# Eight-stage transformer kernel: earlier output products, norm tails placed under the last groups, projections stored over two queues

### What does this kernel compute?

```python
def reference(...):
    x = L0_attn_a_x
    x = x + _L0_attn_a_ref(_layernorm(x), ...)   # 16 heads, rotary part, low-rank projections
    x = x + _L0_ffn_ref(_layernorm(x), ...)      # silu(gate) * up, then down
    x = x + _L0_attn_b_ref(_layernorm(x), ...)   # 16 query heads, one shared key and value
    x = x + _L0_ffn_ref(_layernorm(x), ...)
    x = x + _L1_attn_a_ref(_layernorm(x), ...)   # linear recurrence
    x = x + _L1_ffn_ref(_layernorm(x), ...)      # 16 experts
    x = x + _L1_attn_b_ref(_layernorm(x), ...)   # delta rule
    x = x + _L1_ffn_ref(_layernorm(x), ...)
    return x

def _L0_attn_a_ref(x, W_DQ, W_UQ, W_QR, W_DKV, W_UK, W_UV, W_KR, W_O):
    c_q = x @ W_DQ
    Qc = (c_q @ W_UQ).reshape(B, S, N_HEADS, D_H).transpose(0, 2, 1, 3)
    Qr = rope((c_q @ W_QR).reshape(B, S, N_HEADS, D_HR).transpose(0, 2, 1, 3))
    c_kv = x @ W_DKV
    Kc = (c_kv @ W_UK).reshape(B, S, N_HEADS, D_H).transpose(0, 2, 1, 3)
    Kr = broadcast(rope((x @ W_KR)[:, None, :, :]))
    V = (c_kv @ W_UV).reshape(B, S, N_HEADS, D_H).transpose(0, 2, 1, 3)
    ...
    return attn @ W_O
```

### Which lines change?

In `project_a` the output buffers go from two to four; ScalarE instead of SyncE issues the store of `outk`, right after it has made it; GpSimd clears `Q` and `K` in this stage, and ScalarE issues the loads of the first two head groups after groups 5 and 6, so that `attend` begins with them in place. In `project_out` the product of a group follows one step behind its heads instead of two, and additions, statistics, square root, centring and copies move up by one group; the last group is centred on VectorE. In `gated_mlp` the batches of the norm change from 4, 3 and 1 groups to 4, 2 and 2; GpSimd centres groups 4 and 5 too. In `experts` ScalarE does all the centring inside the loop, in halves, and the tail of groups 4 to 6 moves into the last group's steps; a square-root table is loaded right after the loop.

```diff
 
 EACH = [(g, g + 1) for g in range(NG)]
 LATE = [(0, NG // 2), (NG // 2, NG - 1), (NG - 1, NG)]
+THIRDS = [(0, NG // 2), (NG // 2, NG - 2), (NG - 2, NG)]
...
 
-    def centre_act(self, act, g, prepared):
+    def centre_act(self, act, g, prepared, some=range(GT)):
         act.wait_ge(self.s_shifts, prepared)
         if g >= 2:
             act.wait_ge(self.s_turn, g - 1)
-        for i in range(GT):
+        for i in some:
             t = g * GT + i
             act.activation(self.xn[:, g % 2, i, :], self.X[:, self.tile(g, i), :], ACT.Identity, bias=self.shifts[:, t:t + 1],
...
-        tail = NormTail(st, X, XnT, C, 2, LATE)
...
                 act.activation(act_g[:, n % 2, :], gate[:, n % 2, :], ACT.Silu).then_inc(s_silu, 1)
                 if n == ROOT_AT:
                     tail.root(act, 0)
+                if n == N - 3:
+                    tail.root(act, 1)
                 if ROOT_AT + 4 <= n < ROOT_AT + 4 + NG // 2:
                     tail.out(act, n - ROOT_AT - 4)
-            tail.root(act, 1)
-            tail.centre_act(act, NG // 2 + 1, 1)
             tail.out(act, NG // 2)
+            tail.out(act, NG // 2 + 1)
             tail.root(act, 2)
-            for g in range(NG // 2 + 1, NG):
-                tail.out(act, g)
+            tail.centre_act(act, NG - 2, 1)
+            tail.out(act, NG - 2)
+            tail.out(act, NG - 1)
 
         @block.gpsimd
         def _(pool):
-            for g in range(NG // 2):
+            for g in range(NG - 2):
                 tail.centre(pool, g)
 
...
                 if c == 2 and g:
                     dve.wait_ge(s_res, g)
                     tail.stats(dve, g - 1)
-                    if g - 1 in (NG // 2 - 1, NG - 2):
+                    if g - 1 in (NG // 2 - 1, NG - 3):
                         tail.shift(dve, 0 if g == NG // 2 else 1)
                 if n == ROOT_AT + 1:
                     tail.invert(dve, 0)
-            tail.invert(dve, 1)
-            tail.prepare(dve, 1)
-            tail.centre(dve, NG // 2)
+                if n == N - 2:
+                    tail.invert(dve, 1)
             add(NG - 1)
             dve.wait_ge(s_res, NG)
             tail.stats(dve, NG - 1)
             tail.shift(dve, 2)
-            tail.centre(dve, NG - 2)
             tail.invert(dve, 2)
+            tail.prepare(dve, 2)
             tail.centre(dve, NG - 1)
...
-def project_a(nc, name, XnT, C, W, scratch, V):
+def project_a(nc, name, XnT, C, W, scratch, V, Q, K, load):
...
-        outk = st.sb("outk", [P, 2, GW])
+        RING = 4
+        outq = st.sb("outq", [P, RING, GW])
+        outk = st.sb("outk", [P, RING, GW])
         turned = st.sb("turned", [NTURN, 2, 2, GW])
-        outr = st.sb("outr", [NTURN, 2, GW])
+        outr = st.sb("outr", [NTURN, RING, GW])
...
             for k, n in enumerate(("turn_c", "turn_s")):
                 sp.dma_start(tab[:, k, :], W[n]).then_inc(s_tab, 16)
             for g in range(NG):
-                b, u = g // 2, g % 2
-                cols = slice(u * GW, (u + 1) * GW)
+                b, u = g // 2, g % RING
+                cols = slice(g % 2 * GW, (g % 2 + 1) * GW)
                 sp.wait_ge(s_outq, g + 1)
                 sp.dma_start(scratch.q[b, :, 0:DH, cols], outq[:, u, :]).then_inc(s_sent[u], 16)
-                sp.wait_ge(s_outk, g + 1)
-                sp.dma_start(scratch.k[b, :, 0:DH, cols], outk[:, u, :]).then_inc(s_sent[u], 16)
                 sp.wait_ge(s_outr, g + 1)
                 sp.dma_start(scratch.q[b, :, DH:ROWS_A, cols], outr[0:H * DR, u, :]).then_inc(s_sent[u], 16)
                 keys = outr[H * DR:NTURN, u, :].rearrange("e (a t) -> e a t", a=1).to_broadcast([DR, H, GW])
                 sp.dma_start(scratch.k[b, :, DH:ROWS_A, cols].rearrange("h e t -> e h t"), keys).then_inc(s_sent[u], 16)
-            for u in range(2):
-                sp.wait_ge(s_sent[u], 16 * NSEND * (NG // 2))
+            for u in range(RING):
+                sp.wait_ge(s_sent[u], 16 * NSEND * (NG // RING))
...
             for g in range(NG):
-                u = g % 2
-                if g >= 2:
-                    pool.wait_ge(s_sent[u], 16 * NSEND * (g // 2))
+                u = g % RING
+                if g >= RING:
+                    pool.wait_ge(s_sent[u], 16 * NSEND * (g // RING))
                 pool.wait_ge(s_turned, 2 * g + 2)
-                pool.tensor_tensor(outr[:, u, :], turned[:, u, 0, :], turned[:, u, 1, :], ALU.add).then_inc(s_outr, 1)
+                pool.tensor_tensor(outr[:, u, :], turned[:, g % 2, 0, :], turned[:, g % 2, 1, :],
+                                   ALU.add).then_inc(s_outr, 1)
+                if g == 0:
+                    pool.memset(Q[:, :, :], 0.0).then_inc(s_zero, 1)
+                if g == 1:
+                    pool.memset(K[:, :, :], 0.0).then_inc(s_zero, 1)
...
             for g in range(NG):
-                u = g % 2
-                if g >= 2:
-                    act.wait_ge(s_sent[u], 16 * NSEND * (g // 2))
+                b, u = g // 2, g % RING
+                cols = slice(g % 2 * GW, (g % 2 + 1) * GW)
+                if g >= RING:
+                    act.wait_ge(s_sent[u], 16 * NSEND * (g // RING))
                 act.wait_ge(s_q, g + 1)
                 act.copy(outq[:, u, :], p_q[:, :]).then_inc(s_outq, 1)
                 act.wait_ge(s_k, g + 1)
                 act.copy(outk[:, u, :], p_k[:, :]).then_inc(s_outk, 1)
+                act.wait_ge(s_outk, g + 1)
+                act.dma_start(scratch.k[b, :, 0:DH, cols], outk[:, u, :]).then_inc(s_sent[u], 16)
+                if g in (RING + 1, RING + 2):
+                    act.wait_ge(s_zero, 2)
+                    it = g - RING - 1
+                    load(act, Q, K, it, it, s_load)
+            act.wait_ge(s_load, 16 * 2 * 8)
...
-def attend(nc, name, V, OT, C, scale, load, nload):
+def attend(nc, name, V, OT, C, scale, load, nload, Q, K):
 
 
     with Stage(nc, name) as st:
-        Q = st.sb("Q", [P, 2, S])
-        K = st.sb("K", [P, 2, S])
...
-        s_zero = st.sem("zero")
...
-            sp.wait_ge(s_zero, 2)
-            load(sp, Q, K, 0, 0, s_load[0])
-            load(sp, Q, K, 1, 1, s_load[1])
+            for u in range(2):
+                sp.sem_inc(s_load[u], 16 * nload)
             with sp.Fori(1, LAST + 1) as r:
...
-            pool.memset(Q[:, :, :], 0.0).then_inc(s_zero, 1)
...
-            dve.memset(K[:, :, :], 0.0).then_inc(s_zero, 1)
...
-                    if i == 3 and 2 <= g < NG + 2:
-                        if g == 2:
+                    if i == 3 and 1 <= g <= NG:
+                        if g == 1:
                             pe.wait_ge(s_w, 16)
-                        product(g - 2)
+                        product(g - 1)
...
                 if g >= 2:
                     act.wait_ge(s_y, g - 1)
                 act.copy(headsT[:, g % 2, :, :], p_t[:, :, :]).then_inc(s_copy, 1)
+                if g >= 3:
+                    tail.centre_act(act, g - 3, g - 2)
+                if g >= 2:
+                    tail.root(act, g - 2)
                 if g >= 4:
-                    tail.centre_act(act, g - 4, g - 3)
-                if g >= 3:
-                    tail.root(act, g - 3)
-                if g >= 5:
-                    tail.out(act, g - 5)
+                    tail.out(act, g - 4)
+            tail.centre_act(act, NG - 3, NG - 2)
+            tail.root(act, NG - 2)
+            tail.out(act, NG - 4)
+            tail.centre_act(act, NG - 2, NG - 1)
+            tail.root(act, NG - 1)
             for g in range(NG - 3, NG):
-                tail.centre_act(act, g - 1, g)
-                tail.root(act, g)
-                tail.out(act, g - 2)
-            tail.centre_act(act, NG - 1, NG)
-            for g in range(NG - 2, NG):
                 tail.out(act, g)
...
                 if t + 1 < NT:
                     invert(t + 1)
                 divide(t)
+                if t % GT == 1 and t // GT >= 2:
+                    add(t // GT - 2)
+                if t % GT == 3 and t // GT >= 2:
+                    dve.wait_ge(s_res, t // GT - 1)
+                    tail.stats(dve, t // GT - 2)
+                    tail.shift(dve, t // GT - 2)
                 if t % GT == 1 and t // GT >= 3:
-                    add(t // GT - 3)
-                if t % GT == 3 and t // GT >= 3:
-                    dve.wait_ge(s_res, t // GT - 2)
-                    tail.stats(dve, t // GT - 3)
-                    tail.shift(dve, t // GT - 3)
-                if t % GT == 1 and t // GT >= 4:
-                    tail.invert(dve, t // GT - 4)
-                    tail.prepare(dve, t // GT - 4)
-            for g in range(NG - 3, NG):
+                    tail.invert(dve, t // GT - 3)
+                    tail.prepare(dve, t // GT - 3)
+            for g in range(NG - 2, NG):
                 add(g)
                 tail.invert(dve, g - 1)
                 tail.prepare(dve, g - 1)
                 tail.stats(dve, g)
```

(61 more changed lines are left out.)

### What does the profiler show before the change?

The page is one execution under the profiler, slowest core; times in us unless marked ns, Lnnn a source line. Parts: engine busy times, 40 slices in busy tenths (PEclk is TensorE's granted clock), DMA queues, the critical chain, the costliest instruction groups (busy, mean ns, idle before and its releaser), DMA issues. The chain is left out here.

```text
span 2281.9 us, 44153 instructions
## 1 busy us (share of the span) xinstructions
PE 1954.2 (86%) x15798; PEld 1230.3 (54%) x15798; DVE 1477.7 (65%) x3295; ACT 1016.6 (45%) x1401; POOL 515.7 (23%) x474
## 2 busy tenths in 40 slices
PE   5489989869669999999997877999768797769998
PEld 3244344355324444444445555767548797657776
DVE  4267777754367888888824457877646472557777
ACT  2188888842404665555664342333340201333333
POOL 0100000002300000000000204677561303216666
PEclk9799999989858999999998978999879999969999
DMA  4400000000233233332200010000000004100000
GB/s 105 95 15 21 19 16 21 8 3 0 70 50 46 48 46 53 53 48 46 40 3 1 5 36 1 1 1 1 11 1 1 1 0 139 46 1 10 10 10 10
DMA packets 68773, 62.25 MB, mean 27 GB/s; under 512 B 12908, under 2 KB 51836, under 8 KB 68612
## 3 DMA queue, kind: packets, MB, share of 16 engines
q1 hardware_dynamic: 66848, 60.61, 12.8%
q10 hardware_dynamic: 1812, 0.18, 0.1%
HBM read 37.56 MB, written 12.71 MB: 22 GB/s over the span
## 5 line engine op out<-in xcount | busy, mean ns | idle before, releaser
L1862 POOL TENSOR_TENSOR X<-X,moe_part 128x512 f32<-128x512 f32 x256 | 325.0, 1270 | 208.0 <-DVE moe_part L1817 206.4
L1301 ACT ACTIVATE attn2s_Pr<-attn2s_scores 128x1024 f32<-128x1024 f32 x288 | 282.4, 1022 | 178.5 <-PE attn2s_scores L1189 121.0
L1730 PEld LDWEIGHTS moe_y<-experts_w2T,moe_glu 128*128 128x128 f32 x2048 | 268.0, 192 | 121.5 <-issue 119.0
L1343 DVE TENSOR_REDUCE attn2s_top<-attn2s_rows 128x1 f32<-128x512 f32 (+3 forms) x640 | 298.3, 525 | 54.4 <-PE attn2s_rows L1208 52.9
L733 ACT ACTIVATE attn0s_Pr<-attn0s_scores 128x1024 f32<-128x1024 f32 x288 | 279.3, 1022 | 64.8 <-PE attn0s_scores L667 64.8
L1721 PE MATMUL moe_h<-XnT,experts_w1T 128*128 128x512 f32 x512 | 266.5, 603 | 22.7 <-PEq L54 22.7
L1787 ACT ACTIVATE moe_glu<-moe_limited 128x512 f32<-128x512 f32 x256 | 160.7, 629 | 265.7 <-DVE moe_limited L1808 265.7
L1730 PE MATMUL moe_y<-experts_w2T,moe_glu 128*128 128x128 f32 x2048 | 269.3, 275 | 0.5 <-ACT moe_glu L1787 0.5
L1808 DVE TENSOR_SCALAR moe_limited<-moe_h,experts_b 128x512 f32<-128x512 f32 x256 | 192.1, 750 | 70.5 <-PE moe_h L1721 69.5
L667 PE MATMUL attn0s_scores<-attn0s_Q,attn0s_K 32*128 32x128 f32 (+3 forms) x2304 | 168.8, 408 | 58.0 <-ACT attn0s_Pr L733 23.5
L1817 DVE TENSOR_TENSOR moe_part<-moe_y,routes 128x512 f32<-128x512 f32 x256 | 176.9, 691 | 34.2 <-PE moe_y L1730 1.7
(11 more groups left out here) (367 smaller groups left out, 2901.7 us busy)
## 6 DMA issues: line engine op xcount, KB each, us to landing
attn2s_Qm<-attn_qc SPq DMA_DIRECT2D x144, 64.0 KB
attn2s_Q<-attn_qc SPq DMA_DIRECT2D x144, 64.0 KB
attn0s_K<-attn_k SPq DMA_DIRECT2D x64, 48.0 KB
attn0s_Q<-attn_q SPq DMA_DIRECT2D x64, 48.0 KB
attn_qc<-attn2p_parts SPq DMA_DIRECT2D x8, 384.0 KB
attn2s_Km<-attn_kc SPq DMA_DIRECT2D x144, 16.0 KB
attn2s_K<-attn_kc SPq DMA_DIRECT2D x144, 16.0 KB
X<-in_L_attn_a_x_dram SPq DMA_DIRECT2D x8, 256.0 KB, 5.3
```

Source lines behind the costliest of these rows:

```text
L1301: act.activation(Pr[:, (NB * u + i) % NPR, 2 * h:2 * h + 2, :], scores[:, h, :, :], ACT.Exp, scale=scale).then_inc(s_exp, 1)
L1343: ins = dve.reduce_max(top[:, j, qb, kb // 4 + 1:kb // 4 + 2], rows[:, c % NR, at:end], AX_X)
L1730: mm = pe.matmul(y[:, n % RING, i, :], glu[:, n % RING, i * P:(i + 1) * P], EX.w2T[:, e, :], start=True, stop=True)
L1862: pool.tensor_tensor(xt, xt, part[:, n % RING, :, :], ALU.add).then_inc(s_sum, 1)
```

### How long did it take before?

| what | value |
|---|---|
| time, median of 3 runs | 2284.79 us (2284.23 to 2286.53) |
| profiled execution: its own time, span | 2283.66 us, 2281.9 us |
| TensorE busy, share of the span | 1954.2 us, 86% |
| VectorE, ScalarE, GpSimd busy | 65%, 45%, 23% |
| first weight load of `project_a`, first scores of `attend` | 29.47 us, 108.66 us |
| first `project_out`: last `headsT` copy, last `XnT` copy | 496.98 us, 510.34 us (0.58 long) |
| first `gated_mlp`: last product of the loop ends, last `XnT` copy | 581.72 us, 587.00 us (0.59 long) |
| first `experts`: last addition to `X` ends, last `XnT` copy | 1635.14 us, 1642.50 us (0.58 long) |

### What happened to the run time?

The kernel now needs 0.75% less time.

The changed kernel took 2267.64 us (2265.73 to 2268.07) against 2284.51 us in the same comparison: ratio 0.9925, 95% interval 0.9908 to 0.9942, so 17 us less. The span of the profiled execution went from 2281.9 to 2265.8 us.

| stretch | before, us | after, us | difference |
|---|---|---|---|
| start to the first scores of the first attention | 108.66 | 108.23 | -0.4 |
| first attention, to its output projection | 350.06 | 350.53 | +0.5 |
| first output projection | 53.52 | 43.79 | -9.7 |
| first MLP | 75.35 | 78.72 | +3.4 |
| second attention with its own projections (not edited) | 591.29 | 590.56 | -0.7 |

The account below looks back on a forecast made before the run. The prediction saw the bound at seams, where a chain of small steps or a transfer sets the end while TensorE waits. Terms -16, -15, +4 and -1 sum to -28 us, giving 2257 us, range 2244 to 2272.

Parts of the forecast that it names:

- First projections with the early loads: First projections up to the first scores: faster stores and loads begun early, together -16 us.
- 10 us less for the stores: First projections: four buffers and a second queue bring the group towards 5 us, 10 us over six waiting groups.
- 2 more for issuing them: First projections: 2 us taken off the gain for ScalarE's sixteen early loads.
- Early loads: Start of the first attention: early loads and clears remove nearly all of 8.1 us from first memset to first scores.
- Output projections: Both output projections: centring a step earlier removes transpose waits and shortens the drain, -18 us, counted as -15.
- the drain: Each output projection, after the last copy of heads: 13.9 us loses a step, estimated 3 us.
- the loop gave: Each output projection's loop: some four groups lose most of the 2.22 us transpose wait, estimated 6 us.
- the 3 us held back for VectorE: Output projections: -18 us counted as only -15, for what VectorE's longer order may hold up.
- MLPs: Both MLPs: square-root table behind two XnT copies, two groups centred behind the root; +2 us each, +4 in all.
- Experts: Experts: the tail gets shorter, but its transposes and tables enter the loop; -1 us.
- The strongest way to the other side: Projections and output projections: no gain from two queues, ScalarE stalls, VectorE binds; near 2291 us, slower given 0.03.

### Why was the forecast near, and which terms were off?

The kernel became 17 us faster, from 2284.5 to 2267.6 us. The main cause is the output projection, moved up by one step in both attentions: alone in the kernel before, it took 20.3 us off (2263.2 us, ratio 0.9906). The rest of the change cost about 4 us net. The forecast was 2257 us, 10.6 us too low, because one large term of it did not come at all. That the time still lay inside the stated range, 2244 to 2272 us, was partly luck: of the 15.6 us missing in the first projections, the output projections made up 5.8 by giving more than was counted.

**First projections with the early loads, forecast -16 us, measured -0.4.** This step failed. Its terms were 10 us less for the stores, 8 less for the early loads, and 2 more for issuing them. The forecast read a DMA share of 44% and a ScalarE that waited 5.64 us a group for a store, and held that a second queue and more buffers would use the idle share and bring the group from 6.8 towards 5 us. The store that ScalarE waited for is that of the rotary keys: 128 KB a group, read sixteen times over from four partitions. It came every 6.8 us on average with one queue and two buffers. With the early loads given back to the attention, two queues and four buffers brought it every 7.3 us, the attention's stage began 3.8 us later than in the kernel before, and the time was that of the whole change, 2267.9 us. With the keys computed sixteen times over and stored from 64 partitions, one edit to the kernel before, the group went to 4.3 us, the spacing that TensorE sets where no store holds it, and the kernel from 2284.9 to 2267.4 us; the same edit in the changed kernel gave 2239.0 us. So the 44% was no room: the share is a mean over sixteen engines, and one store held the pace. When that store was split into four transfers of one row each, the share rose from 0.50 to 0.84, the rate stayed at 110 GB/s, and the time did not move (ratio 1.0005). So more engines were not what it lacked; the reading from four partitions is what the runs point to.

Two pages of the Trainium skill bear on this. The Trainium skill's page "DMA: Bandwidth & Descriptors", section "Issuing engines are not separate DMA queues", says that transfers begun by different engines end on the same 16 DMA engines, so that a second issuer saves only issue time. The runs do not contradict it, with 113 GB/s on one queue between 46 and 84 us, and on two 116, or 112 with the early loads given back; but the keys' store held the pace in all three, so they are no test of it. The Trainium skill's page "SBUF — State Buffer", section "Door 1: The DMA port swizzle", says that the rate hangs on how many of SBUF's 16 ports the partitions reach, and puts partitions 64 to 67, where the keys lie, on one port. The runs agree with that as far as they go: 128 KB in 6.8 us is 19 GB/s, and 64 partitions in place of four set it free. No run here told a port from another limit of four partitions, nor from the order in which the rows are written, which changed with the same edit.

**Early loads, part of that -16: forecast to save 8.1 us less 2.** They and the early clears did save 7.9 us: from the start of the attention's stage to the first scores it is 0.2 us in place of 8.1. But the stage starts 7.5 us later, and about half of that, 3.7 us, comes with the loads; the rest is there without them. ScalarE issued the loads, and the issue took 11.08 us for the first four, which take 1.6 us to issue in the attention's own stage. ScalarE stood still for 32.5 us in all, with TensorE waiting for its copies; the last keys' store went out at 99.7 us, against 96.1 with the loads given back and 93.0 before. The forecast took 2 us for this. With the keys stored from 64 partitions the same loads blocked ScalarE for 9.3 us, and the first scores came at 82.3 us.

**Output projections, forecast -15 us, measured -20.8 in the traces and -20.3 alone.** The mechanism was right and the term too small. The 2.22 us wait for centring went, groups come every 4.19 us in place of 6.2 to 7.8, and the drain behind the last copy of heads fell from 13.4 to 9.3 us. In the first attention the loop gave 5.5 us where 6 were forecast, and the drain 4.1 where 3 were. What made the term too small is above all the 3 us held back for VectorE. VectorE is indeed close to the limit, busy 13.8 of 16 us in the loop, but TensorE waited only 1.7 us of these for it. With the waits gone the granted clock in the loop also rose from 0.83 to 1.00; how much of the gain is the clock's was not measured apart.

**MLPs, forecast +4 us, measured +5.8.** Right in kind: the square-root table, loaded before for 1.28 us under the last product, now stands behind two copies to `XnT`, and the last group's root waits for it; two groups are then centred behind that root. The tail grew by 3.0 us in the first MLP. The forecast had +2 for each. The MLPs were not undone in a run of their own, but the traces agree: from the last copy of the stage before to its own last copy, each MLP takes 78.8 to 79.9 us in the four traces with the changed MLPs, and 76.4 to 77.3 in the four with them as before. The output projection without them came out 4.4 us faster than the whole change.

**Experts, forecast -1 us, measured 0.0 in the changed kernel's trace, -3.4 to -3.9 in three others.** The tail lost 3.0 us, since most of its transposes, roots and centring now run between the expert steps. In the changed kernel's trace the loop in front gained 3.0, but there the stage ran its first 11.7 us at a granted clock of 0.50, where three other traces with the same code had 0.78 to 0.86. In those the stage took 256.0 to 256.6 us, against 259.9 to 260.0 with the experts as before. So the moved work cost nothing that these traces show, the term is larger than forecast, and the 0.0 is the clock of one execution. Why the clock rose later there, no run shows.

The strongest way to the other side was that two queues move no more than one, that ScalarE inherits the stalled issue and holds up TensorE, and that the output projections stay bound by VectorE. The first two happened in the projections, though one store held both queues and not their sum; they did not decide the sign, because the output projections came every 4.19 us.

### What carries over to other kernels?

Before adding a queue or buffers to a slow stream of stores, ask which single transfer ends last and from how many partitions it reads: a small tensor broadcast from a few partitions can pace a whole stage while the DMA engines look half idle. A wait that a pipelined loop has in every group (here a transpose waiting 2.2 us for a centring of the same step) can be worth more than the drain: here the loop gave 5.5 us and the drain 4.1. Think twice before issuing transfers from an engine whose copies others wait for: here its stalls took back much of what the early loads saved, and the time with and without them was the same (2267.6 and 2267.9 us). And before reading a cost from one trace of a long stage, look at the granted clock there and at another trace of the same code.

### What was not expected of the hardware?

A DMA busy share does not tell how much room is left: the same bytes at the same rate (113 and 110 GB/s) showed a share of 0.50 and of 0.84, before and after the slow store was split into four transfers, and 0.49 at 153 GB/s once it was read from 64 partitions.

An issue can hold the engine that makes it: four loads of 48 KB took ScalarE 11.08 us to issue behind the slow store, 3.90 us with that store split into four transfers, and 2.02 us with it read from 64 partitions.

The same experts' code took 256.0 us in one execution and 259.9 us in another, with a granted clock of 0.86 and of 0.50 in the first 11.7 us of the stage.
